# First attention split into a projection stage and an attention stage with a second, transposed scores matmul

### Which function is being tuned?

```python
q = jnp.einsum('bse,pe->bsp', emb, W1).reshape(B, H, S, D)      # B 8, H 8, S 512, D 32
k = jnp.einsum('bse,pe->bsp', emb, W2).reshape(B, H, S, D)
v = jnp.einsum('bse,pe->bsp', emb, W3).reshape(B, H, S, D)
q = _rope(q)
k = _rope(k)
scores = jnp.einsum('bhqd,bhkd->bhqk', q, k).astype(jnp.float32) / math.sqrt(H)
attn = jax.nn.softmax(scores, axis=-1).astype(v.dtype)
out = jnp.einsum('bhqk,bhkd->bhqd', attn, v)
out = jnp.swapaxes(out, 1, 2).reshape(B, S, P)
return _row_linear(out, Wo)
# and around it: x = x + _L0_attn_ref(_layernorm(x, axis=-1), W1, W2, W3, Wo)
```

### Which lines change?

The one stage becomes two. The first, `Qkv0`, projects queries and keys with the features on the partitions, rotates them (products on VectorE, sums on GpSimd), rounds them (ScalarE), takes the remainders (GpSimd) and stores both parts to DRAM, in an order that a head can be loaded from; values likewise. No selection matmuls remain. The second stage, `Attn0`, loads each head with its parts stacked on 96 partitions, so that one matmul adds the three products of the parts. It computes the scores twice: once with the queries on the partitions, for VectorE's row maxima alone, and once turned, with the keys on the partitions and the negated maximum as two more contraction rows. The exponential of the turned scores needs no transposes. A column of ones beside the values makes the row sums in the matmul. Of a head's four turned tiles ScalarE rounds three and VectorE the fourth; GpSimd takes all four remainders. The steps run through all 64 heads of the 8 batches without a break. The old stage's functions, all go; of the new ones the core is:

```diff
+        qk0_d = nc.dram_tensor("qk0_d", (NBATCH, 2, H0, 4, D0 // 2, 8, HT0), F32).ap()
+        v0_d = nc.dram_tensor("v0_d", (NBATCH, H0, 2, HT0, QT0, 2 * D0), F32).ap()
...
+            for n in range(NG2):
+                b, kind = divmod(n, 2)
+                sp.wait_ge(S["lo"], n + 1)
+                for c in range(8):
+                    rows = slice(c * D0 // 2, (c + 1) * D0 // 2)
+                    sp.dma_start(qk0_d[b, kind, :, :, :, c, :].rearrange("h a i s -> i (h a) s"),
+                                 A.out[rows, n % 4].rearrange("i h a s -> i (h a) s").bitcast(F32)
+                                 ).then_inc(S[f"st{n % 4}"], 16)
+                if kind == 1:
+                    sp.wait_ge(S["v_lo"], 2 * (b + 1))
+                    for odd in range(2):
+                        for c2 in range(2):
+                            rows = slice(odd * HT0, (odd + 1) * HT0)
+                            sp.dma_start(v0_d[b, odd::2, c2].rearrange("t s j d -> s t (j d)"),
+                                         A.v[rows, b % 2, c2].rearrange("s t j d -> s t (j d)").bitcast(F32)
+                                         ).then_inc(S[f"vst{b % 2}"], 16)
...
+            for n in range(NG2 + 1):
+                at = n % 3
+                if n % 2 == 1 and n // 2 + 2 < NBATCH:
+                    pool.wait_ge(S["xn"], n // 2 + 2)
+                    ln_gpsimd(pool, S, n // 2 + 2)
+                if n < NG2:
+                    pool.wait_ge(S["by_sin"], n + 1)
+                    nc.gpsimd.tensor_tensor(A.by_cos[:, at, 0], A.by_cos[:, at, 0], A.by_sin[:, at, 1], ALU.subtract
+                                            ).then_inc(S["sum"], 1)
+                    nc.gpsimd.tensor_tensor(A.by_cos[:, at, 1], A.by_cos[:, at, 1], A.by_sin[:, at, 0], ALU.add
+                                            ).then_inc(S["sum"], 1)
+                if n:
+                    at, slot = (n - 1) % 3, (n - 1) % 4
+                    pool.wait_ge(S["hi"], n)
+                    full = A.by_cos[:, at].rearrange("p a (h s) -> p h a s", s=HT0)
+                    nc.gpsimd.tensor_tensor(A.out[:, slot, :, 2:4], full, A.out[:, slot, :, 0:2].bitcast(F32),
+                                            ALU.subtract).then_inc(S["lo"], 1)
...
+            def hi(n):
+                at, slot = n % 3, n % 4
+                act.wait_ge(S[f"st{slot}"], 128 * (n // 4))
+                act.wait_ge(S["sum"], 2 * (n + 1))
+                nc.scalar.activation(A.out[:, slot, :, 0:2], A.by_cos[:, at].rearrange("p a (h s) -> p h a s", s=HT0),
+                                     ACT.Copy).then_inc(S["hi"], 1)
...
+            def turn(n):
+                at, ps, kind = n % 3, n % 2, n % 2
+                dve.wait_ge(S["ab_ps"], n + 1)
+                dve.wait_ge(S["lo"], max(n - 2, 0))
+                cos, sin = (w[:, kind].unsqueeze(1).to_broadcast([P, 2 * H0, HT0]) for w in (A.cos, A.sin))
+                ab, by_cos, by_sin = (w.rearrange("p a (h s) -> p (a h) s", s=HT0)
+                                      for w in (A.ab_ps[:, ps], A.by_cos[:, at], A.by_sin[:, at]))
+                nc.vector.tensor_tensor(by_cos, ab, cos, ALU.mult)
+                nc.vector.tensor_tensor(by_sin, ab, sin, ALU.mult).then_inc(S["by_sin"], 1)
...
+            def group(n):
+                b, kind = divmod(n, 2)
+                if n >= 2:
+                    pe.wait_ge(S["by_sin"], n - 1)
+                if kind == 0:
+                    pe.wait_ge(S["xT_lo"], KD * (b + 1))
+                for part in range(2):
+                    cols = slice(kind * D + part * P, kind * D + (part + 1) * P)
+                    for k in range(KD):
+                        last = matmul3(A.ab_ps[:, n % 2, part], A.w_hi[:, k, cols], A.w_lo[:, k, cols],
+                                       A.xT_hi[:, b % 2, k, :], A.xT_lo[:, b % 2, k, :], k == 0, k == KD - 1)
+                last.then_inc(S["ab_ps"], 1)
...
+            NQ, NV, NP, NPT = 6, 7, 4, 5
+            NM = 96
...
+        LS0, LA0 = 8, 13
...
+        def attn0_sync(sp, S):
+            A = Attn0
+            for n in range(NH0):
+                b, h = divmod(n, H0)
+                at = n % A.NQ
+                parts = [qk0_d[b, kind, h].rearrange("(p a) i c s -> p (a i) (c s)", a=2) for kind in range(2)]
+                both = [qk0_d[b, kind, h].rearrange("a i c s -> (a i) (c s)") for kind in range(2)]
+                if n >= A.NQ:
+                    sp.wait_ge(S["sT_ps"], QT0 * (n - A.NQ + 1))
+                sp.dma_start(A.q[0:2 * D0, at].bitcast(F32), both[0]).then_inc(S[f"q{at}"], 16)
+                sp.dma_start(A.q[2 * D0:3 * D0, at].bitcast(F32), parts[0][0]).then_inc(S[f"q{at}"], 16)
+                sp.dma_start(A.k[0:D0, at].bitcast(F32), parts[1][0]).then_inc(S[f"k{at}"], 16)
+                sp.dma_start(A.k[D0:3 * D0, at].bitcast(F32), both[1]).then_inc(S[f"k{at}"], 16)
+                at = n % A.NV
+                if n >= A.NV:
+                    sp.wait_ge(S["av"], QT0 * (n - A.NV + 1))
+                sp.dma_start(A.v[:, at, :, 0:2 * D0].bitcast(F32), v0_d[b, h].rearrange("c s j d -> (c s) j d")
+                             ).then_inc(S[f"v{at}"], 16)
...
+            def shift(n):
+                pool.wait_ge(S["s_read"], S_ITEM[QT0 * n + QT0 - 1] + 1)
+                if n >= 2:
+                    pool.wait_ge(S["s_ps"], M_ITEM[n - 2] + 1)
+                to, m = A.shift[:, n % 2], A.neg_max[:, n % 3]
+                nc.gpsimd.tensor_copy(to[:, :, A.NM].bitcast(F32R), m).then_inc(S["shift_hi"], 1)
+                pool.wait_ge(S["shift_hi"], n + 1)
+                nc.gpsimd.tensor_tensor(to[:, :, A.NM + 1], m, to[:, :, A.NM], ALU.subtract).then_inc(S["shift"], 1)
+            for g in range(NG0 + LS0 + 3):
+                e = g - LS0 - 3
+                n, i = divmod(g, QT0)
+                if i == 0 and 1 <= n <= NH0:
+                    shift(n - 1)
+                if 0 <= e < NG0:
+                    if e % QT0 == QT0 - 1:
+                        pool.wait_ge(S["pT_hi_dve"], e // QT0 + 1)
+                    else:
+                        pool.wait_ge(S["pT_hi"], 3 * (e // QT0) + e % QT0 + 1)
+                    pool.wait_ge(S["av"], max(e - A.NPT + 1, 0))
+                    nc.gpsimd.tensor_tensor(A.pT_lo[:, e % A.NPT], A.prob[:, e % A.NP],
+                                            A.pT_hi[:, e % A.NPT].bitcast(F32), ALU.subtract).then_inc(S["pT_lo"], 1)
...
+            for g in range(NG0 + TAIL0):
+                e = g - LS0 - 1
+                if 0 <= e < NG0:
+                    act.wait_ge(S["sT_ps"], e + 1)
+                    act.wait_ge(S["pT_lo"], max(e - A.NP + 1, 0))
+                    nc.scalar.activation(A.prob[:, e % A.NP], A.sT_ps[:, e % 2], ACT.Exp).then_inc(S["prob"], 1)
+                if 0 <= e - 1 < NG0 and (e - 1) % QT0 < QT0 - 1:
+                    act.wait_ge(S["prob"], e)
+                    act.wait_ge(S["av"], max(e - A.NPT, 0))
+                    nc.scalar.activation(A.pT_hi[:, (e - 1) % A.NPT], A.prob[:, (e - 1) % A.NP], ACT.Copy
+                                         ).then_inc(S["pT_hi"], 1)
...
+            def read_shift(n):
+                at = M_ITEM[n]
+                dve.wait_ge(S["s_ps"], at + 1)
+                nc.vector.tensor_copy(A.q[A.NM:A.NM + 2, n % A.NQ], A.s_ps[A.NM:A.NM + 2, at % 2]
+                                      ).then_inc(S["s_read"], 1)
+            def o_sb(n):
+                dve.wait_ge(S["av"], QT0 * (n + 1))
+                dve.wait_ge(S["oT_ps"], max(n - 1, 0))
+                rows = slice(0, 2 * D0 + 1)
+                to = A.o_sb[rows, n % 2].rearrange("p (a c s) -> p a c s", a=2, c=8)
+                src = A.o_ps[rows, n % 2].rearrange("p (c a s) -> p a c s", a=2, c=8)
+                    last = nc.vector.tensor_copy(to[:, half], src[:, half])
+                last.then_inc(S["o_sb"], 1)
+            def o_red(n):
+                b, h = divmod(n, H0)
+                dve.wait_ge(S["oT_ps"], n + 1)
+                if h == 0:
+                    dve.wait_ge(S["on_hi"], max(b - 1, 0))
+                nc.vector.tensor_copy(A.row_sum[:, b % 2, :, h], A.oT_ps[:, :, 2 * D0]).then_inc(S["o_sum"], 1)
+                nc.vector.tensor_reduce(A.o_all[:, b % 2, :, h * D0:(h + 1) * D0],
+                                        A.oT_ps[:, :, 0:2 * D0].rearrange("p j (a d) -> p j d a", a=2),
+                                        AX.X, ALU.add).then_inc(S["o_red"], 1)
...
+            for g in range(NG0 + TAIL0):
+                if g < NG0:
+                    n, i = divmod(g, QT0)
+                    at = S_ITEM[g]
+                    dve.wait_ge(S["s_ps"], at + 1)
+                    nc.vector.tensor_reduce(A.neg_max[:, n % 3, i:i + 1], A.s_ps[:, at % 2, :], AX.X, ALU.max,
+                                            negate=True).then_inc(S["s_read"], 1)
+                n, i = divmod(g, QT0)
+                if i == 2 and 1 <= n <= NH0:
```

(235 more changed lines are left out.)

507 lines of the change are left out of this document (149 added, 358 removed).

### Where does the old version spend its time?

How to read it: one execution, slowest core, us unless ns; L and a number is a source line. 1 busy time by engine, 2 the same in 40 slices (tenths; PEclk the granted TensorE clock), 3 DMA queues, 4 the chain that set the end, 5 groups by cost and what they waited for, 6 DMA issues and landing times. The chain is left out here.

```text
span 3365.4 us, 52378 instructions
## 1 busy us (share of the span) xinstructions
PE 2963.8 (88%) x17852; PEld 2498.1 (74%) x17852; DVE 2330.3 (69%) x4313; ACT 1957.9 (58%) x4126; POOL 1288.6 (38%) x1231
## 2 busy tenths in 40 slices
PE   7999978888888789999389967599999999996997
PEld 6898866666666578898388856477777777775886
DVE  6533457777777764334788768688888888886885
ACT  4444437666667634444355433278888888884553
POOL 3201332222222032014132347666676766763321
PEclk9999978999999989999699979899999999998998
DMA  5457310000000023453200046732222222211001
GB/s 176 162 212 277 133 37 1 1 0 0 0 0 0 1 85 141 176 213 118 78 0 0 1 160 240 264 98 74 67 68 75 68 68 70 73 36 52 0 0 51
DMA packets 120416, 275.58 MB, mean 82 GB/s; under 512 B 20119, under 2 KB 55959, under 8 KB 113303
## 3 DMA queue, kind: packets, MB, share of 16 engines
q1 hardware_dynamic: 108694, 177.74, 16.3%
q0 software_dynamic: 11520, 95.24, 7.6%
HBM read 182.35 MB, written 90.58 MB: 81 GB/s over the span
## 5 line engine op out<-in xcount | busy, mean ns | idle before, releaser
L143 PE MATMUL psum<-rounded 128*128 128x512 f32 (+3 forms) x1856 | 668.3, 360 | 114.7 <-DVE x L1505 32.6
L144 PE MATMUL psum<-rounded 128*128 128x512 f32 (+3 forms) x1856 | 649.4, 350 | 0.0
L145 PE MATMUL psum<-rounded 128*128 128x512 f32 (+3 forms) x1856 | 648.6, 349 | 0.0
L2039 POOL TENSOR_TENSOR plain<-plain 128x512 f32<-128x512 f32 x512 | 517.2, 1042 | 248.4 <-DVE plain L2092 248.4
L143 PEld LDWEIGHTS psum<-rounded 128*128 128x128 f32 (+1 forms) x1856 | 367.2, 198 | 163.4 <-issue 86.8
L557 DVE TENSOR_TENSOR rounded<-plain,rounded 128x512 fp32r<-128x512 f32 x272 | 187.8, 691 | 382.3 <-ACT rounded L374 375.3
L2055 ACT ACTIVATE plain<-psum,plain 128x512 f32<-128x512 f32 x512 | 354.3, 692 | 164.5 <-DVE plain L2082 164.1
L2082 DVE TENSOR_REDUCE plain<-psum 128x1 f32<-128x512 f32 x512 | 351.6, 687 | 133.8 <-PE psum L2133 121.6
L145 PEld LDWEIGHTS psum<-rounded 128*128 128x128 f32 (+1 forms) x1856 | 366.2, 197 | 34.8
L144 PEld LDWEIGHTS psum<-rounded 128*128 128x128 f32 (+1 forms) x1856 | 367.6, 198 | 23.9
L2086 DVE TENSOR_TENSOR rounded<-psum,rounded 128x512 fp32r<-128x512 f32 x512 | 347.7, 679 | 6.5 <-ACT rounded L2061 5.7
(11 more groups left out here) (205 smaller groups left out, 6468.6 us busy)
## 6 DMA issues: line engine op xcount, KB each, us to landing
qk_d<-rounded SPq DMA_DIRECT2D x40, 1024.0 KB, 5.2
rounded<-qk_d SPq DMA_DIRECT2D x512, 64.0 KB, 2.0
rounded<-qk_d SPq DMA_DIRECT2D x128, 128.0 KB, 2.6
y_sorted<-plain SPq DMA_DIRECT2D x19, 512.0 KB, 3.7
plain<-x_sorted SPq DMA_DIRECT2D x18, 512.0 KB, 11.4
v_d<-rounded SPq DMA_DIRECT2D x8, 1024.0 KB, 4.0
rounded<-v_d SPq DMA_DIRECT2D x32, 256.0 KB, 3.4
plain<-in_L_ffn_w_dram SPq DMA_DIRECT2D x4, 1024.0 KB, 6.8
```

The source lines that it names most:

```text
L143: nc.tensor.matmul(out_, w_hi, v_hi, start=start, stop=False)
L144: nc.tensor.matmul(out_, w_hi, v_lo, start=False, stop=False)
L145: return nc.tensor.matmul(out_, w_lo, v_hi, start=False, stop=stop)
L2039: nc.gpsimd.tensor_tensor(pr, pr, A.r_sum[:, at:at + 1].to_broadcast([P, SEQ]), ALU.mult).then_inc(S["norm"], 1)
```

### What were the times without the change?

| | before |
|---|---|
| median of 3 runs | 3364.64 us (3363.68 to 3366.46) |
| profiled execution, its own time | 3367.27 us |
| span of the profiled execution | 3365.4 us |
| TensorE busy | 2963.8 us (88%) |
| VectorE busy | 2330.3 us (69%) |
| ScalarE busy | 1957.9 us (58%) |
| GpSimd busy | 1288.6 us (38%) |
| mean granted TensorE clock | 0.945 of full |

### What was predicted before the run?

The prediction took VectorE as the new attention's fullest engine and stores as the projection's main cost: 180 + 455 + 8 = 643 us against 712, 69 us less and a little more, so 3290 us, between 3200 and 3375.

### Did it help?

Run time went down by 4.0%.

| | before | after |
|---|---|---|
| median of 4 runs each | 3364.58 us (3363.68 to 3366.46) | 3230.22 us (3228.82 to 3234.53) |
| ratio after to before | | 0.9602, 95% interval 0.9586 to 0.9619 |
| span of the profiled execution | 3365.4 us | 3226.9 us |
| mean granted TensorE clock | 0.945 | 0.944 |

The change made the kernel 134 us faster. The prediction said 3290 us, 75 us faster.

The account below looks back on a forecast made before the run.

Parts of the forecast that it names:

- three terms: First attention: old stage about 712 us; replaced by a projection stage of 180 us and a new attention of about 455 us.
- the barrier of 8 us: Between the new stages: one more barrier, counted as 8 us on top of projection and attention.
- The 11 us a head: Old first attention stage: about 712 us for 64 heads, or 11 us a head.
- 5.9 us of work a head: New attention, VectorE: 4.8 us of maxima and 512-column passes plus about 1.1 us of reductions and per-batch work.
- The share of 0.87: New attention: VectorE as busy as in the second attention, 486 of 560 us, so a head takes 6.8 us.
- a GpSimd remainder at 1.29 us: New attention, GpSimd: four remainders a head, 4 x 1.29 = 5.1 us, and the shift.
- the transfers' short runs of 256 bytes: Projection stage: storing 16 MB of queries and keys, 4096 runs on each transfer engine, takes 110 to 170 us.
- the guess of 27 to 40 ns: Projection stage's stores: one 256-byte run takes a guessed third to half of the bound of about 0.08 us.
- the engines' own chain: Projection stage: GpSimd's passes for 16 groups take 82 us, about 115 us with weights and start.
- The strongest way to be slower: Projection stage's stores at their bound, 4096 x 0.08 = 330 us: stage about 370 us, kernel 3485 us.

### Why was the prediction right in direction and too small in size?

The change splits the first attention into a projection stage and a stage with turned scores. The forecast was 3290 us, from 180 us for the projection, 455 for the attention and 8 for a barrier against 712 for the old stage. Measured were 3230.2 us against 3364.6, ratio 0.960 (0.959 to 0.962), inside the range of 3200 to 3375.

**The main cause.** The old stage stopped at each batch: 31 us on average between the last row maximum of one batch and the first of the next, 217 us over the seven breaks. The new attention runs through all 64 heads and also has shorter steps: 378.4 us from first to last row maximum where the old stage took 659.3. About 207 of these 281 us are breaks and 74 are steps. The price is the projection stage: from the first load the first maximum comes 140 us later than before, and the time from the last maximum to the end is 9 us longer. What stays is the gain of about 132 us in this part. The split into breaks and steps comes from the two traces. An old kernel without the stacking of queries and keys alone gained 65 us, so the stacking is about a third of the breaks; the rest holds the value splitting, the drain and the refill, of which none was taken out by itself.

**The forecast erred by three terms.** It had 69 us for this part, and 132 were measured: the old stage was 22 us longer than forecast, the new attention 42 us shorter (the barrier of 8 us is inside the measured stages), and the projection stage 9 us longer. The two large errors lean the same way, and both made the forecast too small.

**The old stage was mis-sized, 712 us for 734.** Its first load goes out at 449.7 us and its last addition ends at 1183.7 us. The forecast began at 470 us, at a stretch where the clock was low (0.50), and missed 20 us of loading and preparation. The 11 us a head was right: a batch of 8 heads took 87.9 us.

**The attention was mis-sized, 455 us for 413, by the engine and by the share.** The forecast named VectorE as the fullest engine, with 5.9 us of work a head, and took its busy share from the second attention, 0.87. In the trace GpSimd is busy 96% and VectorE 91%, with 5.8 and 5.5 us of work in each head of 6.06 us; over the whole loop a head takes 5.94 us, not 6.8. The share of 0.87 belonged to a loop that TensorE filled, 556.85 of 560 us; here two engines ran above 0.9.

That GpSimd sets the pace is shown best by the run that moved all rounding from VectorE to ScalarE: VectorE fell to 83%, GpSimd stayed full (97%), and 16 us went, while its remainders became 14 us shorter in sum and the waits before them fell from 10.9 to 2.3 us. With one of GpSimd's four remainders and its matmul left out as well, another 31 us went, of which the matmul alone could give at most about 12. VectorE is close behind. With one more maximum a head on VectorE, only 0.4 of the 0.69 us came through, so it had roughly 0.3 us of slack; with a remainder moved from GpSimd to VectorE nothing was gained (3234.2 us), VectorE being 96% busy then.

**The two engines slow each other, which the forecast did not price.** It put a GpSimd remainder at 1.29 us, and it took 1.41 on average in full run: 1.27 at its quickest and 2.27 at its slowest. VectorE's rounding from SBUF takes 0.41 to 1.19 us, and the remainder on VectorE 0.69 to 1.59. The maxima, read from PSUM, keep their 0.69 us throughout.

```profile
L1109 POOL TENSOR_TENSOR rounded<-plain,rounded x256: 1265/1291/2265, 651.5 to 1034.9; 128x512 fp32r<-128x512 f32 x128
L1206 DVE CAST rounded<-plain x64: 412/856/1190, 655.0 to 1032.2; 128x512 fp32r<-128x512 f32 x64
```

Which of the two pays differs with how they meet. In the changed kernel a rounding that began at 677.16 us, 0.70 us into a remainder, took 0.86 us, and the remainder kept its 1.28. With one more maximum on VectorE a remainder began at 682.20 us, just 0.06 us before a rounding: the rounding took its 0.41 us and the remainder 1.61. The Trainium skill, page SBUF — State Buffer, section "Who interferes with whom", says that VectorE's copies and casts in a mode with two ports contend with GpSimd for a pair of ports, which whoever issues first holds for the whole instruction, and that a VectorE operation with two SBUF inputs contends with a GpSimd operation that reads SBUF. The trace agrees that one of the two waits for the other, with the cast going from 0.41 to 1.19 us and the reductions not slowed at all. That the first to start always goes first it does not show: in the second of these cases the remainder starts 0.06 us ahead by the trace and is the one that gets longer.

**The projection stage was sized nearly right, 180 us for 189, but one of its two chains was under-sized.** The forecast let the transfers' short runs of 256 bytes fill 110 to 170 us. A batch's 16 stores in such runs took 15.3 us in the quiet end of the stage: 512 runs on each of 16 transfer engines, 30 ns a run, inside the guess of 27 to 40 ns, and 123 us for all 4096. The stores followed each other almost without a gap from 477 us on. But the engines' own chain, forecast at 115 us, took 147: they worked from 452 to 599 us, no engine above 65% busy in it, each waiting for the next, and only the 39 us behind it were transfers alone. With runs of 8 KB the same bytes took 9.7 us in the quiet end, so the short runs cost about 11 ns each; but then the stores waited 34 us for GpSimd's remainders, and the kernel gained only 15 us. So the short runs are not the stage's main cost. The number came out near because the stores, the chain that the forecast sized well, ended last.

**The strongest way to be slower did not come.** It put a short run at 0.08 us, the bound from a 4 KB load of single words; a run took 0.03 us.

### What carries over to other kernels?

Count the breaks of a pipelined loop first: the time from the last item of one round to the first of the next was worth 207 us here, and all shorter steps together 74. The price of removing it was a stage that has to be sized as a chain, not by its fullest engine. Before work is moved from one engine to another, price it beside what runs there: rounding moved to VectorE slowed GpSimd's passes, and taking it back to ScalarE, with 67% of its time used, was 16 us faster. Where two engines are both above 90%, as here, count on no more from relieving the first than the distance to the second: a remainder moved from one to the other gained nothing.

### What was not expected of the hardware?

A VectorE pass that reads SBUF lasted up to three times its shortest time beside GpSimd's passes (0.41 to 1.19 us for 128x512), and VectorE's per-batch product of 128x1024 took 1.89 us where the kernel before, with GpSimd idle, took 1.23 us. Stores in 256-byte runs from 16 partitions moved about 166 GB/s with almost nothing else running (599 to 634 us), and 233 GB/s in 8 KB runs (599 to 620 us). In the old kernel without stacking, after a wait of 4 us TensorE ran for 4 us at a granted clock of 0.50, the lower of its two levels (1.2 and 2.4 GHz), and was back at 1.00 some 6 us after the wait.

```profile
599.00:634.00 35.00, 0.00 (x0) 0.00 (x0) 1.29 (x2) 0.27 (x1) 2.24 (x1) 0.50 0.84 166
```

```profile
599.00:620.00 21.00, 0.00 (x0) 0.00 (x0) 1.28 (x2) 0.00 (x0) 2.44 (x2) 0.50 0.89 233
```
